# Row maxima by way of DRAM, and V of two units in three passes

## What was changed

The joined maxima go to `nmr`, 8 values on each partition, and from there to a DRAM array `row_max` ordered by query, as 1,024 elements of 4 bytes; two loads of one row of 512 queries each bring them back into `QR`. The turning and ScalarE's copy stay for unit 0 alone, and TensorE waits for the rows ahead of the fourth pass of tile 0 in place of ahead of the whole tile. V of units 0 and 1 is computed as before, each unit with its own products; from unit 2 on V of two units is computed together, half of the key tiles in each of two units, in float32r with high and low parts: three products of 256 columns for each key tile. For it the V weights of two units are loaded together, ScalarE makes their high parts, and GpSimd their low parts. The order of SyncE's program changes with it.

```diff
+        def load_vg(i):
+            if i > 1:
+                sp.wait_ge(wv_low, i - 1)
+            a = 2 * i % PAIRS
+            sp.dma_start(wvg[:, :, :], wqkv[a:a + 2, :, 2, :].rearrange("a p n -> p a n")).then_inc(ld_vg, 16)
+        def store_rows(u):
+            sp.wait_ge(joined, u + 1)
+            sp.dma_start(row_max[u].rearrange("h (t p) -> p h t", t=QT), nmr[:, :, :].bitcast(F32), allow_slow_non_contiguous=True).then_inc(rows_stored, 16)
+        def load_rows(u):
+            sp.wait_ge(st_done, u * STU)
+            sp.wait_ge(rows_stored, 16 * u)
+            for h in range(2):
+                sp.dma_start(QR[DH * h:DH * h + 1, :].bitcast(F32), row_max[u, h:h + 1, :]).then_inc(rows_in, 16)
         load_qk(1)
+        load_vg(1)
         for u in range(UNITS):
             if u + 2 < UNITS:
                 load_qk(u + 2)
-            if u + 1 < UNITS:
-                load_v(u + 1)
+            if u == 0:
+                load_v(1)
+            if u % 2 == 0 and u // 2 + 2 < GROUPS_V:
+                load_vg(u // 2 + 2)
+            if u >= 1:
+                store_rows(u)
             if u >= 2:
                 load_wo(u - 1)
+            if u >= 1:
+                load_rows(u)
...
+        def values_low(i):
+            pool.wait_ge(wv_high, i)
+            nc.gpsimd.tensor_tensor(wv_lo[:, :, :], wvg[:, :, :], wv_hi[:, :, :].bitcast(F32), ALU.subtract)\
+                .then_inc(wv_low, 1)
         with pool.Fori(1, PAIRS - 1) as i:
-            sums(2 * i, 0)
+            weights_low(2 * i + 2)
+            values_low(i + 1)
+            sums(2 * i, 0, split=False)
             sums(2 * i + 1, 1)
...
# ScalarE, in each unit
-            v_copy(u, par)
+            if u == 0:
+                v_copy(0)
+                v_copy(1)
+            else:
+                v_part(u)
             q_high(u + 1, other)
-            rows(u)
+            if u == 0:
+                rows(0)
             if split:
                 weights_high(u + 2)
+            if u % 2 == 0 and u // 2 + 1 < GROUPS_V:
+                values_high(u // 2 + 1)
...
# VectorE, join
-            nc.vector.tensor_tensor(nmw[:, :, :, 0], nm2[:, :, 0, :], nm2[:, :, 1, :], ALU.min).then_inc(joined, 1)
+            nc.vector.tensor_tensor(nmr[:, :, :].rearrange("p h t -> p t h"), nm2[:, :, 0, :], nm2[:, :, 1, :], ALU.min)\
+                .then_inc(joined, 1)
...
# TensorE
+        def project_v_part(u):
+            g, t0 = value_part(u)
+            b = g // (GROUPS_V // B)
+            pe.wait_ge(wv_low, g)
+            for t in range(VT):
+                at = KEY_AT[t0 + t]
+                dst = psS[1][:, 2 * P * t:2 * P * t + 2 * P]
+                hi, lo = [w[:, :, :].rearrange("p a n -> p (a n)") for w in (wv_hi, wv_lo)]
+                nc.tensor.matmul(dst, kv_hi[:, b, at:at + P], hi, start=True, stop=False)
+                nc.tensor.matmul(dst, kv_hi[:, b, at:at + P], lo, start=False, stop=False)
+                last = nc.tensor.matmul(dst, kv_lo[:, b, at:at + P], hi, start=False, stop=True)
             last.then_inc(v_done, 1)
# score_tile
+                if n == 0 and j == len(parts) - 1:
+                    if u == 0:
+                        pe.wait_ge(rows_out, 1)
+                    else:
+                        pe.wait_ge(rows_in, 32 * u)
# unit
-            project_v(u, vb)
+            project_v_part(u)
-            max_rows(u)
+            pe.wait_ge(max_done, u * 2 * QT + 2 * QT)
```

More of the change, by code:

```diff
@@ L43 @@
 LAST_SUMS = 4
+GROUPS_V = UNITS // 2
+VT = KT // 2
 COMB_AT = 10
@@ L77, in build @@
     wv = sb("wv", [P, P])
+    wvg = sb("wvg", [P, 2, P])
+    wv_hi = sb("wv_hi", [P, 2, P], F32R)
+    wv_lo = sb("wv_lo", [P, 2, P], F32R)
     wq_hi = sb("wq_hi", [P, 2, P], F32R)
@@ L88, in build @@
     KR = sb("KR", [P, P], F32R)
-    V = [sb(f"V{u}", [P, KT, P]) for u in range(2)]
+    V = [sb(f"V{g}", [P, 2, KT, P]) for g in range(2)]
     nm2 = sb("nm2", [P, QT, 2, 2])
     nmw = sb("nmw", [P, QT, 2, DH])
+    nmr = sb("nmr", [P, 2, QT], F32R)
     PR = [sb(f"PR{u}", [P, KT, 2, S]) for u in range(2)]
@@ L128, in build @@
     cb = [PR[b][:, :, :, :].rearrange("p k h s -> p (k h) s") for b in range(B)]
+    row_max = nc.dram_tensor("row_max", [UNITS, 2, S], F32, kind="Internal").ap()
     comb_rows = nc.dram_tensor("comb_rows", [B, E_N, S], F32, kind="Internal").ap()
@@ L148, in build @@
     bias_ready, con_normed = sem("bias_ready"), sem("con_normed")
+    ld_vg, wv_high, wv_low = (sem(n) for n in ("ld_vg", "wv_high", "wv_low"))
     kv_high, kv_low, wq_high, wq_low = (sem(n) for n in ("kv_high", "kv_low", "wq_high", "wq_low"))
@@ L166, in build @@
     stored = sem("stored")
+    rows_stored, rows_in = sem("rows_stored"), sem("rows_in")
     def turn_bank(b):
@@ L195, in h_tile, with value_part @@
         return h_kept[CHUNKS[g][1]] if kept(g) else hT[g % 3][:, :]
+    def value_part(u):
+        return ((u + 1) // 2, 0) if u % 2 else (u // 2, VT)
     def den_bank(u):
@@ L365, in _ @@
         latents_normed(1)
-        sums(0, 0)
+        weights_low(2)
+        values_low(1)
+        sums(0, 0, split=False)
         expert_weights_low(0, w1s)
@@ L408, in k_high, with v_copy, v_part, values_high @@
             nc.scalar.activation(KH[nb][:, :].rearrange("p (a n) -> p a n", a=2), key_halves, ACT.Copy).then_inc(k_hi, 1)
-        def v_copy(u, par):
+        def v_copy(u):
             act.wait_ge(v_done, u + 1)
-            nc.scalar.activation(V[par][:, :, :].rearrange("p k n -> p (k n)"), psS[1][:, 0:KT * P], ACT.Copy).then_inc(v_out, 1)
+            nc.scalar.activation(V[0][:, u, :, :].rearrange("p k n -> p (k n)"), psS[1][:, 0:KT * P], ACT.Copy).then_inc(v_out, 1)
+        def v_part(u):
+            g, t0 = value_part(u)
+            act.wait_ge(v_done, u + 2)
+            nc.scalar.activation(V[g % 2][:, :, t0:t0 + VT, :].rearrange("p a k n -> p k a n"),
+                                 psS[1][:, 0:KT * P].rearrange("p (k a n) -> p k a n", k=VT, a=2), ACT.Copy).then_inc(v_out, 1)
+        def values_high(i):
+            act.wait_ge(ld_vg, 16 * i)
+            nc.scalar.activation(wv_hi[:, :, :], wvg[:, :, :], ACT.Copy).then_inc(wv_high, 1)
         def exp_tile(u, par, b, n):
@@ L486, in _ @@
         inputs_high(1)
-        with act.Fori(1, PAIRS // 2) as i:
+        for i in range(1, PAIRS // 2):
             unit(2 * i, 0, 0)
             unit(2 * i + 1, 1, 0)
-        with act.Fori(PAIRS // 2, PAIRS - 1) as i:
+        for i in range(PAIRS // 2, PAIRS - 1):
             unit(2 * i, 0, 1)
@@ L493, in _ @@
         unit(UNITS - 2, 0, 1, split=False)
-        v_copy(UNITS - 1, 1)
-        rows(UNITS - 1)
         token_deviations(0)
@@ L654, in join @@
             dve.wait_ge(max_done, (u + 1) * 2 * QT)
-            if not isinstance(u, int) or u > 0:
-                dve.wait_ge(mrow_done, u)
-            nc.vector.tensor_tensor(nmw[:, :, :, 0], nm2[:, :, 0, :], nm2[:, :, 1, :], ALU.min).then_inc(joined, 1)
+            if isinstance(u, int) and u == 0:
+                nc.vector.tensor_tensor(nmw[:, :, :, 0], nm2[:, :, 0, :], nm2[:, :, 1, :], ALU.min).then_inc(joined, 1)
+                return
+            if not isinstance(u, int) or u > 1:
+                dve.wait_ge(rows_stored, (u - 1) * 16)
+            nc.vector.tensor_tensor(nmr[:, :, :].rearrange("p h t -> p t h"), nm2[:, :, 0, :], nm2[:, :, 1, :], ALU.min)\
+                .then_inc(joined, 1)
         def add_out(u, b):
@@ L941, in project_q, with project_v @@
             parts_product(left[0], 0, kv_hi[:, b, lat_cols], kv_lo[:, b, lat_cols]).then_inc(q_done, 1)
[L943 to L946, removed]
+        def project_v(u, tiles):
+            if tiles[0] == 0:
+                pe.wait_ge(ld_v, 16 * (u + 1))
+                if u == 1:
+                    pe.wait_ge(v_out, 1)
+            for t in tiles:
+                last = nc.tensor.matmul(psS[1][:, P * t:P * t + P], kvT[:, 0, KEY_AT[t]:KEY_AT[t] + P], wv[:, :],
+                                        start=True, stop=True)
+            if tiles[-1] == KT - 1:
+                last.then_inc(v_done, 1)
+        def project_v_part(u):
+            g, t0 = value_part(u)
+            b = g // (GROUPS_V // B)
[7 more added lines that the diff above has]
+                last = nc.tensor.matmul(dst, kv_lo[:, b, at:at + P], hi, start=False, stop=True)
             last.then_inc(v_done, 1)
@@ L988, in weigh_values @@
                     cols = slice(DH * h, DH * h + DH)
-                    last = nc.tensor.matmul(value_bank(u)[cols, :], V[par][:, j, cols], PR[par][:, j, h, :], start=j == 0,
+                    last = nc.tensor.matmul(value_bank(u)[cols, :], V[u // 2 % 2][:, u % 2, j, cols], PR[par][:, j, h, :], start=j == 0,
                                             stop=j == KT - 1)
@@ L994, in denominators @@
         def denominators(u, par):
-            pe.wait_ge(rows_out, u + 2)
             pe.wait_ge(sum_done, u + 1)
@@ L1059, in score_tiles @@
```

(18 more changed lines are left out.)

## What the kernel has to compute

```python
q = (lat @ Wq)             # 512 queries of 128 -> 64 per head
k, v = kv_input @ Wk, kv_input @ Wv   # kv_input: 154 context rows and the 512 latents
sim = (q @ k.T) * DIM_HEAD ** -0.5
sim = sim - max(sim, axis=-1)
alphas = softmax(where(mask, sim, -inf))
out = concat_heads(alphas @ v) @ Wo
```

## Where the time went without the edit

| | |
|---|---|
| Median of 3 runs | 368.74 us (368.72 to 369.98) |
| The profiled execution | 368.73 us, its span 366.9 us |
| TensorE (PE) busy | 354.9 us, 97% of the span |
| VectorE (DVE) busy | 256.3 us, 70% |
| GpSimd (POOL) busy | 214.0 us, 58% |
| ScalarE (ACT) busy | 177.4 us, 48% |
| Granted TensorE clock, mean | 1.0 |
| The chain that ended last | TensorE 84%, VectorE 6%, ScalarE 3%, DMA 2% |

### One profiled run, no edit

The page is one execution under the profiler, slowest core; times in us unless marked ns, Lnnn a source line. Parts: engine busy times, 40 slices in busy tenths (PEclk is TensorE's granted clock), DMA queues, the critical chain, the costliest instruction groups (busy, mean ns, idle before and its releaser), DMA issues.

```text
span 366.9 us, 5777 instructions
## 1 busy us (share of the span) xinstructions
PE 354.9 (97%) x2123; PEld 213.1 (58%) x2123; DVE 256.3 (70%) x440; ACT 177.4 (48%) x224; POOL 214.0 (58%) x126
## 2 busy tenths in 40 slices
PE   8779999999999999999999999999999999999996
PEld 3347474747474747474747474747474646366562
DVE  5897884948494949494949494949494966388674
ACT  2258482727272727272828272728281666238230
POOL 3356979876666767676767575858584841500000
PEclk9999999999999999999999999999999999999999
DMA  6600000000101010100000000010000000330062
GB/s 173 198 21 16 7 16 14 18 29 2 29 2 29 2 29 2 29 2 29 2 29 2 29 3 29 2 29 2 14 5 11 7 2 7 126 109 0 5 205 82
DMA packets 13696, 12.32 MB, mean 34 GB/s; under 512 B 2260, under 2 KB 10952, under 8 KB 13672
## 3 DMA queue, kind: packets, MB, share of 16 engines
q1 hardware_dynamic: 13384, 11.92, 10.8%
q10 hardware_dynamic: 288, 0.07, 0.1%
HBM read 11.39 MB, written 0.59 MB: 33 GB/s over the span
## 4 chain that ended last, share of the span: by engine, by line
PE 84%; DVE 6%; ACT 3%; DMA 2%; SPq 2%; issue 1%; POOL 1%; DVEq 0%
PE psS L979 24%; PE psX L989 22%; PE psX L953 7%; PE psS L946 5%; PE psX L999 4%; PE psX L1018 4%; PE psS L923 2%; ACT PR L419 2%; SPq L282 2%; PE psS L928 2%; PE psX L967 2%; DVE nm L649 2%; PE psS L989 1%; PE psX L910 1%; PE psS L929 1%; PE psS L930 1%
## 5 line engine op out<-in xcount | busy, mean ns | idle before, releaser
L353 POOL TENSOR_TENSOR SUM<-SUM,PR 128x1024 f32<-128x1024 f32 x62 | 147.2, 2374 | 5.8
L649 DVE TENSOR_REDUCE nm<-psX 128x2 f32<-128x672 f32 x128 | 104.5, 852 | 14.1 <-PE psX L953 13.0
L419 ACT ACTIVATE PR<-psS 128x1024 f32<-128x1024 f32 x64 | 64.0, 1026 | 102.5 <-PE psS L979 102.4
L348 POOL TENSOR_TENSOR SUM<-PR 128x1024 f32<-128x1024 f32 x16 | 38.4, 2397 | 82.0 <-ACT PR L419 69.8
L989 PE MATMUL psX<-PR,V 128*64 128x512 f32 x360 | 83.2, 596 | 0.0
L629 DVE STREAM_TRANSPOSE dturn<-psX 128x512 f32<-128x512 f32 x15 | 10.7, 717 | 63.3 <-PE psX L999 63.3
L989 PEld LDWEIGHTS psX<-PR,V 128*64 128x64 f32 x360 | 24.6, 137 | 45.2 <-issue 45.2
L953 PE MATMUL psX<-KH,QH 64*128 64x336 f32 x256 | 41.1, 354 | 3.1 <-DVE nm L649 1.7
L979 PE MATMUL psS<-QH,KH 64*128 64x512 f32 x192 | 40.0, 413 | 0.9 <-ACT PR L419 0.2
L953 PEld LDWEIGHTS psX<-KH,QH 64*128 64x128 f32 x256 | 23.9, 184 | 27.4 <-issue 13.0
L979 PE MATMUL psS<-QH,KL 64*128 64x512 f32 x192 | 38.0, 390 | 0.0
(11 more groups left out here) (185 smaller groups left out, 491.6 us busy)
## 6 DMA issues: line engine op xcount, KB each, us to landing
PR<-comb_rows SPq DMA_DIRECT2D x32, 128.0 KB, 3.0
wqk<-in_wqkv SPq DMA_DIRECT2D x16, 128.0 KB, 2.1
wv<-in_wqkv SPq DMA_DIRECT2D x16, 64.0 KB, 1.8
wop<-in_wo SPq DMA_DIRECT2D x16, 64.0 KB, 1.7
w1s<-in_w SPq DMA_DIRECT2D x1, 544.0 KB, 5.1
w3s<-in_w SPq DMA_DIRECT2D x1, 544.0 KB, 6.8
x_tok<-in_xt SPq DMA_DIRECT2D x2, 256.0 KB, 3.5
acc<-in_xT SPq DMA_DIRECT2D x1, 512.0 KB, 7.3
```

What stands on the lines that cost most here:

```text
L348: nc.gpsimd.tensor_tensor(s[:, :, :], pr[:, 0], pr[:, 1], ALU.add).then_inc(sum_step if tiles > 2 else sum_done, 1)
L353: nc.gpsimd.tensor_tensor(s[:, :, :], s[:, :, :], pr[:, t], ALU.add)\
L419: nc.scalar.activation(PR[par][:, n, :, :].rearrange("p h s -> p (h s)"), psS[n % 2][:, :], ACT.Exp, scale=SCALE, **bias)\
L649: nc.vector.tensor_reduce(nm2[:, n // 2, n % 2, :], psX[n % 2][:, :].rearrange("p (h n) -> p h n", h=2)[:, :, 0:HALF], AX.X, ALU.max, nega ...
```

## Forecast, written ahead of the run

TensorE, busy 97% of the span, was taken as the bound. Waits of 30 us in five units, some 3 more in unit 2 and 1 in odd units, 34 - 12 saved = 22 us more: 391 us, range 374 to 414.

## Timing with the edit

The edit cost 31.8% of the run time.

The kernel after takes 486.11 us (median of 4 runs, 484.72 to 488.27) against 368.73 us before: a ratio of 1.318, 95% interval 1.312 to 1.323. That is 117 us more.

The account below looks back on a forecast made before the run.

Parts of the forecast that it names:

- The landing: Store of the maxima to DRAM: lands between 1.6 us (32 KB store) and 6.5 us (1,024 rows of 512 B) after issue; 4.5 taken.
- A store issued at the join may just do: Before tile 0's last pass: a store issued at the join's end, 110.86, has 7.5 us until rows are needed at 118.4.
- this way back: Loads bringing the stored rows back from DRAM: 2.5 us after the store's landing.
- the other ten units: TensorE's waits for the rows outside the five V-load-delayed units: odd units perhaps 1 us together.
- The order: SyncE's queue, even units 2 to 10: V load awaiting GpSimd delays the store; five TensorE waits of 6 us, 30 us.
- The work removed: On TensorE: turning of the maxima, about 0.5 us per unit, and 0.3 us from V's products; 12 us over 15 units.
- V's 0.3 us: V's products on TensorE, 1.50 us per unit, replaced by nine of 256 columns: estimated to save 0.3 us.

## Looking back

### Why the prediction was wrong

I forecast 391 us, with a range of 374 to 414 us; the kernel took 486.1 us, against 368.7 us before.

**The main cause.** The store of the row maxima as single elements of 4 B, beside each other in DRAM, lands only 9.9 us after its issue, and so TensorE stands in all 15 units that take their maxima through DRAM: 94.3 us of waits. With the elements 64 B apart the same 1,024 pieces landed after 2.8 us; with 256 pieces of 4 B side by side it was 7.7 us, with 256 runs of 16 B 2.4 us. With the elements spread and the store issued ahead of the V load the kernel took 363.0 us, with 0.3 us of waits for the rows: nothing else of the change costs time on this scale.

**The landing, which failed.** I put it between 1.6 us (a store of 32 KB in long rows) and 6.5 us (a load of 1,024 rows of 512 B) and took 4.5 us. It was 9.9 us, over the upper bound. I had compared the number of pieces and their bytes. The rows that I compared with write each piece to a place of its own; here 16 elements, from 16 partitions, go to each 64 B. The Trainium skill, page "DMA: Bandwidth & Descriptors", section "Rules for kernel authors", says that an access without a contiguous last dimension becomes one descriptor for each element; this trace agrees, with 17,778 packets under 512 B in place of 2,260. The 15 stores of 1,024 elements are 15,360 of the 15,518 more. The same page of the Trainium skill, section "Specifications", says that below 512 B a transfer is done by read-modify-write. That would let neighbouring elements disturb each other. That this is the mechanism is argued, and no run shows it: the runs of 16 B and the elements 64 B apart are under 512 B too, and they landed soon. The runs show only that it matters how closely the pieces fall, and why stays open.

**"A store issued at the join may just do", which failed with it.** I gave the store and the loads 7.5 us. The store takes 9.9 us, and the rows are used about 1.6 us after the loads are issued (I had 2.5 us for this way back): 11.5 us, 4.0 us too many. So the other ten units waited too, 3.2 to 5.0 us each, where I had 1 us for all together. With the load of the next V weights moved behind the store, all 15 units waited 3.0 to 4.6 us and the kernel took 448.4 us.

**The order, which was right but mis-sized.** That the V load, waiting for GpSimd's subtraction, holds up the store in even units 2 to 10 is what the trace shows: the subtraction ends at 179.86, the store is issued at 180.33. I had 6 us for each wait and some more in unit 2; they were 9.3 to 10.9 us and 14.1 us in unit 2, mainly by the landing. What the order costs depends on the landing: moving the load was worth 37.7 us with the slow landing and 48.0 us (411.0 against 363.0 us) with the elements spread. The waits fell by about the same, 35.9 and 37.0 us; but only with the elements spread was no wait left to slow TensorE behind it, and its busy time fell by 11.4 us (357.7 to 346.3 us), against 0.9 us (377.0 to 376.1 us) with the slow landing.

**The clock, which I left out.** A TensorE that had stood came back slow: over the 2 us behind each of the 15 waits the granted clock is 0.50 to 0.67, pairs of products follow at 0.42 us after the wait and at 0.23 us some 5 us later, and the mean granted clock fell from 1.0 to 0.877. With the elements spread and the store first, the same 2,021 products at clock 1.0 kept TensorE busy for 346.3 us, in the kernel after for 377.0 us: 30.7 us of slower work. A full clock would not give all of it back, since the next wait absorbs a part: with additional products in the waits the clock was 0.978 and the kernel took 470.0 us with more work, 16 us less, which is a lower bound. The Trainium skill, page "TensorE: Matmul & The Clock Gate", section "HAM oscillation", says that waits for DMA between groups of products bring TensorE back to its lower clock again and again; this trace agrees, with the 0.50 to 0.67 behind every wait.

**The work removed, which I took too high.** I had 12 us over 15 units, 0.5 us for the turning and 0.3 us for V. With the V part kept and the turning put back, a unit gains 0.27 us and the kernel some 2 us (a ratio of 0.993); with nothing waiting the two together give 0.54 us a unit, and 1.0 us is paid at the start, so that 5.8 us are left by the spans of the two profiled executions (366.9 and 361.1 us). So V's 0.3 us was about right, and the turning gave about half of its 0.5 us. It was too small to matter beside the waits.

**The sum.** Waits for the rows of 94.3 us and 30.7 us of slower products, less the 8.6 us by which TensorE's busy time falls when nothing waits (354.9 us before, 346.3 us with the elements spread and the store first), make 116.4 us of the 117.4 by which the span grew. Busy times have modelled ends, so a few us may lie between these terms. The direction was right, and so was the way by which the kernel lost; 391 us was off because a term that I had bounded from unlike transfers was over twice as long, in every unit in place of five.

### What to carry to other kernels

A store to DRAM isn't sized by its bytes or its pieces alone: look at which pieces land beside each other. If a turning by DMA is wanted, spread the elements or give each partition a longer run, and count the way back as well. Where one engine issues all transfers in order, a store on the path to the bottleneck belongs ahead of loads that wait for a slow engine. A wait put into a bottleneck that had none also cost the clock behind it here.

### What the runs showed of the hardware

- Stores from 128 partitions, medians: 1,024 elements of 4 B side by side in DRAM landed after 9.9 us and 256 after 7.7 us, 64 B apart 1,024 after 2.6 to 2.8 us, 256 runs of 16 B after 1.9 to 2.4 us. How far apart is far enough, and whether the elements of one DMA queue or of several disturb each other, was not tried.
- The load of `wop`, issued just behind the store on the same engine, landed after 8.4 us in place of 1.7 us; TensorE waited for none of these loads.
- Reading 512 elements 64 B apart into one partition took 4.1 to 4.3 us.
- Weights read by every fourth float32r column: 299 ns a load on average, 184 ns for adjacent ones.
